# Weighing the kept exponentials in the matmul that turns them, with their sums and scaled identities on ScalarE

## What was changed

The sum of the kept exponentials and the multiplication by the reciprocals leave VectorE. ScalarE takes the exponentials of the sixteen picked values of each chunk (nine real ones and stand-ins) with a running sum, VectorE inverts the sums, and ScalarE scales four identity matrices by them. TensorE multiplies the kept exponentials by these matrices where it transposed the weights before. The diff also moves the first correlation ahead of the second row's spectrum, the statistics of row 3 ahead of the first pick, and several copies of ScalarE in the loop's last rows.

```diff
-        wts = sb1("wts", [P, C, S])
+        diag = sb1("diag", [P, C, S])
+        nine = sb1("nine", [P, C, 16])
...
             def exponentials(b):
...
                 if b:
-                    act.wait_ge(w_built, b)
+                    act.wait_ge(wt_mm, b)
                 for c in range(C):
                     a.activation(expc[:, c, :], bank[:, CORR_BANK[u], c * S:(c + 1) * S], ACT.Exp,
                                  bias=ntop[:, u, c:c + 1]).then_inc(exp_c, 1)
+
+            def weights_scaled(b):
+                u = b % 2
+                act.wait_ge(picked, PICKS * b + 2 * C + 1)
+                for c in range(C):
+                    a.activation(nine[:, c, :], top16[:, u, c, :], ACT.Exp, bias=ntop[:, u, c:c + 1],
+                                 accum_out=vsum[:, u, 0, c:c + 1]).then_inc(nine_sum, 1)
+                act.wait_ge(inv_sum, b + 1)
+                if b:
+                    act.wait_ge(wt_mm, b)
+                for c in range(C):
+                    a.activation(diag[:, c, :], ident, ACT.Copy, scale=vsum[:, u, 1, c:c + 1]).then_inc(w_scaled, 1)
...
             rows_spectrum(2)
+            act.wait_ge(rest_in, 32)
+            weights_scaled(0)
             for b in range(B):
                 weights_turned(b)
...
                 if b == 5:
                     attention_high(0)
+                if b == 6:
                     for c in range(C):
                         base_high(c)
-                if b == 6:
                     ahead_high(0, "c")
                     attention_high(1)
                     attention_high(2)
+                if b + 1 < B:
+                    weights_scaled(b + 1)
+                if b == B - 1:
                     turned_high(0, 0)
                     turned_high(1, 1)
...
                 dve.wait_ge(picked, PICKS * b + PICKS)
+                dve.wait_ge(nine_sum, C * b + C)
+                v.reciprocal(vsum[:, u, 1, :], vsum[:, u, 0, :]).then_inc(inv_sum, 1)
                 dve.wait_ge(exp_c, C * b + C)
                 v.scalar_tensor_tensor(expc[:], less[:, 1, :, 0:S], TAKEN, expc[:],
                                        ALU.is_equal, ALU.mult).then_inc(exp_kept, 1)
-                dve.wait_ge(exp_kept, b + 1)
-                v.reduce_sum(vsum[:, u, 0, :], expc[:], AX).then_inc(summed, 1)
-                dve.wait_ge(summed, 2 * b + 1)
-                v.reciprocal(vsum[:, u, 1, :], vsum[:, u, 0, :]).then_inc(summed, 1)
-                dve.wait_ge(summed, 2 * b + 2)
-                if b:
-                    dve.wait_ge(wt_mm, b)
-                v.tensor_tensor(wts[:], expc[:],
-                                vsum[:, u, 1, :].unsqueeze(2).broadcast_to([P, C, S]), ALU.mult).then_inc(w_built, 1)
...
             first_stats(2)
             first_products(0)
+            first_stats(3)
             pick_eight(0)
             first_products(1)
-            first_stats(3)
             pick_ninth(0)
...
             def weights_turned(b):
-                pe.wait_ge(w_built, b + 1)
+                pe.wait_ge(exp_kept, b + 1)
                 if b + 2 < B:
                     pe.wait_ge(x_spec_out, b + 1)
                 for c in range(C):
-                    last = t.transpose(bank[:, TURN_BANK, c * P:(c + 1) * P], wts[:, c, :], ident)
+                    pe.wait_ge(w_scaled, C * b + c + 1)
+                    last = mm(bank[:, TURN_BANK, c * P:(c + 1) * P], expc[:, c, :], diag[:, c, :])
                 last.then_inc(wt_mm, 1)
...
             context_spectra(1)
+            pe.wait_ge(rest_in, 32)
+            correlate(0)
             rows_spectrum(1)
...
-            pe.wait_ge(rest_in, 32)
-            correlate(0)
             context_spectra(2)
```

More of the change, by code:

```diff
@@ L219, in flamingo_kernel @@
         exp_kept = sem("exp_kept")
-        exp_c, summed, w_built = (sem(n) for n in ("exp_c", "summed", "w_built"))
+        exp_c, nine_sum, inv_sum, w_scaled = (sem(n) for n in ("exp_c", "nine_sum", "inv_sum", "w_scaled"))
         wt_mm, wt_out, we_mm, wo_mm, inv_mm = (sem(n) for n in ("wt_mm", "wt_out", "we_mm", "wo_mm", "inv_mm"))
```

## The computation

```python
qf = jnp.fft.fft(q, axis=2)
kf = jnp.fft.fft(k, axis=2)
corr = jnp.fft.ifft(qf * jnp.conj(kf), axis=2).real
topk = int(C * np.log(L))                      # 9
w, idx = jax.lax.top_k(corr.transpose(0, 1, 3, 2), topk)
w = jax.nn.softmax(w, axis=-1)
pos = jnp.arange(L)[:, None]
out = jnp.zeros_like(v)
for i in range(topk):
    g = jnp.minimum(idx[:, :, None, :, i] + pos, L - 1)
    out = out + w[:, :, None, :, i] * jnp.take_along_axis(v, g, axis=2)
```

## The kernel as it stood

| | |
|---|---|
| time, median of 3 runs (lowest to highest) | 470.78 us (463.72 to 470.89) |
| profiled execution: time, span | 466.43 us, 464.6 us |
| granted TensorE clock, share of full speed | 0.985 |
| busy: TensorE products / weight loads | 420.0 us (90%) / 327.5 us (71%) |
| busy: VectorE | 268.6 us (58%) |
| busy: ScalarE | 138.3 us (30%) |
| busy: GpSimd | 130.6 us (28%) |
| chain that ended last | PE 62%, DVE 21%, issue 8%, ACT 4%, DMA 3%, SP's queue 2%, POOL 1% |

### Its profile

How to read it: one execution, slowest core, us unless ns; L and a number is a source line. 1 busy time by engine, 2 the same in 40 slices (tenths; PEclk the granted TensorE clock), 3 DMA queues, 4 the chain that set the end, 5 groups by cost and what they waited for, 6 DMA issues and landing times.

```text
span 464.6 us, 6760 instructions
## 1 busy us (share of the span) xinstructions
PE 420.0 (90%) x2320; PEld 327.5 (71%) x2320; DVE 268.6 (58%) x800; ACT 138.3 (30%) x278; POOL 130.6 (28%) x170
## 2 busy tenths in 40 slices
PE   5776998988899779899999989999999999899996
PEld 2443654445598667788889878787878888678884
DVE  3699799999786763533553445445454243464442
ACT  3544455442244302422242323122231221111010
POOL 2463754549354315888400000000000000000000
PEclk9999999989999997999999999999999999999999
DMA  5797112201142416363503041200200000000001
GB/s 199 226 362 212 35 51 75 63 0 62 57 134 90 130 38 214 120 210 120 193 28 121 29 151 45 55 27 28 76 1 22 5 24 0 24 1 20 5 23 47
DMA packets 21986, 38.55 MB, mean 83 GB/s; under 512 B 5800, under 2 KB 9640, under 8 KB 21056
## 3 DMA queue, kind: packets, MB, share of 16 engines
q1 hardware_dynamic: 19888, 31.10, 20.8%
q0 software_dynamic: 1776, 6.95, 4.3%
q10 hardware_dynamic: 288, 0.07, 0.1%
HBM read 25.29 MB, written 8.39 MB: 72 GB/s over the span
## 4 chain that ended last, share of the span: by engine, by line
PE 62%; DVE 21%; issue 8%; ACT 4%; DMA 3%; SPq 2%; POOL 1%; DVEq 0%; ACTq 0%
PE bank L1240 58%; PE bank L1250 3%; DVE less L899 1%; DVE mx L1037 1%; DVE cT L854 1%; DVE delay_terms L928 1%; DVE qp L854 1%; DVE less L886 1%; ACT qp L622 1%; DVE expc L902 1%; DMA q_turn<-qp 1%; DVE vsum L905 1%; DVE top L893 1%; DVE wts L911 1%; SPq L440 1%
## 5 line engine op out<-in xcount | busy, mean ns | idle before, releaser
L1037 DVE TENSOR_REDUCE mx<-bank 128x4 f32<-128x512 f32 x64 | 43.7, 689 | 62.4 <-PE bank L1240 62.2
L1240 PEld LDWEIGHTS bank<-vx,ET 128*128 128x128 f32 x512 | 67.3, 192 | 4.4
L802 ACT ACTIVATE ET<-bank 128x512 f32<-128x512 f32 x64 | 38.1, 596 | 106.1 <-PE bank L1240 106.1
L1240 PE MATMUL bank<-vx,ET 128*128 128x119 f32 x512 | 67.0, 272 | 0.0
L498 POOL TENSOR_TENSOR var_eps<-mv,eps 128x1 f32<-128x1 f32 x8 | 1.5, 190 | 196.5 <-DVE mv L850 196.5
L1240 PE MATMUL bank<-never,ident_bf 128*128 128x512 bf16 x128 | 50.6, 395 | 6.8 <-DVE mx L1037 5.9
L1240 PE MATMUL bank<-MA,qp 128*128 128x512 f32 x192 | 49.3, 402 | 1.7 <-DVE X L1128 1.7
L1240 PE MATMUL bank<-MB,WQ 128*128 128x512 f32 x192 | 48.7, 402 | 1.7 <-DVE WQ L854 1.5
L1240 PEld LDWEIGHTS bank<-MB,WQ 128*128 128x128 f32 x192 | 35.0, 188 | 10.2 <-DVE WQ L854 3.0
L1240 PEld LDWEIGHTS bank<-MA,qp 128*128 128x128 f32 x192 | 34.6, 188 | 9.0 <-DVE X L1128 2.5
L1240 PE MATMUL bank<-qst,kst 100*128 100x512 f32 x64 | 38.3, 598 | 0.0
(11 more groups left out here) (147 smaller groups left out, 733.0 us busy)
## 6 DMA issues: line engine op xcount, KB each, us to landing
qst<-q_turn SPq DMA_DIRECT2D x96, 64.0 KB, 2.0
q_turn<-qp SPq DMA_DIRECT2D x4, 1024.0 KB, 4.2
kst<-k_turn SPq DMA_DIRECT2D x96, 32.0 KB, 1.8
ctx_s<-in_ctx SPq DMA_DIRECT2D x8, 256.0 KB, 2.9
X<-in_x SPq DMA_DIRECT2D x8, 256.0 KB, 3.5
spectra<-spectra SPq DMA_DIRECT2D x16, 128.0 KB, 2.4
ctx_s<-in_ctx_turned SPq DMA_DIRECT2D x8, 256.0 KB, 2.7
k_turn<-kp SPq DMA_DIRECT2D x4, 512.0 KB, 2.8
```

The lines of the kernel that those rows point to most:

```text
L802: a.activation(ET[:, s % 4, :, :], bank[:, LESS_RING[s % 2], :], ACT.Exp, scale=DH ** -0.5).then_inc(probs, 1)
L1037: v.reduce_max(mx[:, b % 2, :, r, 2 * half:2 * half + 2].rearrange("p e j -> p j e"), max_bank(b, n).rearrange("p (j e s) -> p j e s", j=2 ...
L1240: return t.matmul(o, l, r, start=start, stop=stop)
```

## Forecast, written ahead of the run

VectorE was taken to pace the delay loop, TensorE the later part. Seven periods' 7 us, less up to 2.5 us, plus about 1 us, was summed to 5 to 7 us: 463.5 us beside 470.78, 8 in 10 within 457.0 to 470.0.

## Measured

The kernel now needs 1.2% more time.

The kernel became slower: 471.45 us (median of 20 runs, 467.73 to 477.56) against 465.66 us (20 runs, 463.72 to 471.64), a ratio of 1.012, 95% interval 1.0099 to 1.014. The profiled execution took 472.4 us, its span 470.6 us.

A forecast was written before the change was run, and what follows sets the result against it.

The forecast's parts named there:

- VectorE sets the pace, and the change takes 1.4 us of each period off it; TensorE is then nearly as tight: Delay loop: VectorE busy 11.55 of 12 us loses about 1.4 us per period; 1.0 us gained in each of about seven.
- The new start saves about 1 us: Start of the kernel: the new order of the work there was to save about 1 us.
- The loop's end gives back up to 2.5 us: Near the loop's end: four folded-weight copies on ScalarE precede the context copies, delaying GpSimd's split and key products up to 2.5 us.
- The later part, bound by TensorE, carries the gain to the end: Later part of the kernel: bound by TensorE, it should carry the net gain of 5 to 7 us to the end.
- The strongest way to a slower kernel: Every period: ScalarE starts sums late, VectorE waits 2 us, late weights on top: 476 us; slower by over 2% given 0.06.

## Looking back

### Why the prediction was wrong

The main cause of the slower time is the order of ScalarE's last copies, which the same diff changed. Two groups moved: four copies of the folded weight went one row later, ahead of the context copies, and two copies of the turned rows went behind the last turned weights. With these two moves alone, in the kernel before, it took 473.74 us instead of 465.50. With both undone in the changed kernel it took 464.85 us instead of 471.45. What is left of the change then, the new arithmetic with the new start, is level with the kernel before (464.85 against 465.50 us, ratio 0.9987, interval 0.996 to 1.0013) and not 5 to 7 us faster. The new arithmetic by itself was not run.

The forecast of 463.5 us also stood on a loose base. Its terms (7 us, less up to 2.5, plus 1) come to 5.5 to 8 us and not to 5 to 7, and the 470.78 us beside it were the median of three runs; over 20 runs the kernel before took 465.66 us.

Point by point:

- **VectorE sets the pace, and the change takes 1.4 us of each period off it; TensorE is then nearly as tight.** Right for a period, too high for the loop. The three rows from row 3 to row 6 took 32.07 instead of 35.69 us, 1.2 us each, and TensorE was then busy for 12.00 of 12 us. The four float32 products took 1.05 us (put at 1.0) and VectorE's wait for the sums 0.20 to 0.28 us in the rows between the first and the last (put at 0 to 0.3). But seven such periods were counted, 7 us and 1 us more for the start: at row 3 the changed kernel was 0.68 us ahead, at row 6 4.3 us.
- **The new start saves about 1 us.** Right in sign, probably low in size: with the old start put back alone the changed kernel took 475.59 us (four runs, 472.41 to 478.98), 4.1 us more. In the two traces TensorE's wait for the copies at 40 us is 3.21 us with the new start and 6.13 with the old. The two parts of the start were not tried apart.
- **The loop's end gives back up to 2.5 us.** This is the step that failed first. The stretch from row 6's turned weights to the first feed-forward product grew by 5.1 us, from 16.21 to 21.35 us. The prediction counted only the copies of the folded weight: with them alone put back the stretch was 17.44 us and the time 468.16 us. It overlooked the other move. With both groups put back the stretch was 15.23 us, so by these executions, one for each kernel, the copies of the folded weight cost 4.0 us (19.20 us with only the other group put back) instead of up to 2.5, and the copies of the turned rows, counted at nothing, 2.2 us. ScalarE works through its list in order, so copies that were ready at 98.5 us stood from 103.8 to 110.5 us behind a copy that waited for TensorE; VectorE, in order as well, idled 7.81 us, and its 4 us of work (low parts, residual sum, norm, keys) began only at 111.6 us; TensorE, whose products had ended at 113.5 us, stood still for 2.82 us until it was done. With the copies of the turned rows alone put back the wait was 0.45 us and the time 468.77 us.
- **The later part, bound by TensorE, carries the gain to the end.** It failed too, and not by the moves alone. From the first feed-forward product to the end it took 354.3 instead of 349.1 us, and with both moves undone still 352.4 us. TensorE's granted clock stood at half in more places: summed over stretches of 2 us from 116 to 460 us (one at 0.50 counts 1 us), it was short of full by 3.4 us before, 8.5 us after and 6.8 us with both moves undone. If TensorE had work throughout, an estimate, that costs 5.1 and 3.4 us more than before, and this part grew by 5.2 and 3.3 us.

Most of it lies at one place. At the same transpose of TensorE (265.56 us before, 265.79 after, 259.54 with both moves undone) the kernel after was only 0.2 us behind the kernel before, and the one with both moves undone 6.0 us ahead. There ScalarE waits for a store of queries to land, and TensorE for what follows from it. TensorE's timeline behind that wait and at the next common wait, in the kernel before, the kernel after, and the one with both moves undone:

```profile
277.67 1.08 PE L1240 MATMUL bank<-WR,qp 128*128 128x128 f32 x8 [1.30 <-DVE qp L854]
...
315.56 1.66 PE L1240 MATMUL bank<-MA,qp 128*128 128x512 f32 x6 [0.85 <-DVE X L1128]
```

```profile
278.96 1.81 PE L1251 MATMUL bank<-WR,qp 128*128 128x128 f32 x8 [2.30 <-DVE qp L872]
...
320.02 1.65 PE L1251 MATMUL bank<-MA,qp 128*128 128x512 f32 x6 [0.84 <-DVE X L1139]
```

```profile
273.51 1.91 PE L1251 MATMUL bank<-WR,qp 128*128 128x128 f32 x8 [3.11 <-DVE qp L872]
...
314.35 1.66 PE L1251 MATMUL bank<-MA,qp 128*128 128x512 f32 x6 [0.85 <-DVE X L1139]
```

From that transpose to the second line of each pair the kernel after loses 4.2 us to the kernel before, the one with both moves undone 4.8 us. All six profiled executions with the new arithmetic, whatever the order of the copies or of the start, wait 2.09 to 3.21 us here, and in all six the clock falls to half behind the wait. The two without it, the kernel before and the one with the two moves alone, wait 1.30 and 1.18 us and keep the full clock. So in these eight executions the loss goes with the new arithmetic, and it takes back about what the loop gained. Why the store lands later beside it is not shown.

A smaller place, in the kernel after, is a wait of 1.6 us for VectorE's low parts of the context, which both kernels have. TensorE's timeline there, first in the kernel before, then after: the same twelve products take 1.69 and 2.53 us.

```profile
127.56 1.69 PE L1240 MATMUL bank<-cT,WK 128*128 128x256 f32 x12 [1.61 <-DVE cT L854]
```

```profile
128.41 2.53 PE L1251 MATMUL bank<-cT,WK 128*128 128x256 f32 x12 [1.62 <-DVE cT L872]
```

Busy time in stretches of 2 us around it, before and then after; the third number from the right is the granted clock, full (2.4 GHz) before and half (1.2 GHz) after:

```profile
128.00:130.00 2.00, 2.00 (x20) 2.00 (x19) 1.91 (x7) 0.00 (x0) 0.78 (x3) 1.00 0.26 72
130.00:132.00 2.00, 2.00 (x18) 1.97 (x18) 1.51 (x2) 0.08 (x1) 2.00 (x3) 1.00 0.25 76
```

```profile
128.00:130.00 2.00, 1.59 (x9) 1.59 (x10) 1.92 (x7) 0.00 (x0) 0.01 (x1) 0.73 0.33 70
130.00:132.00 2.00, 2.00 (x12) 2.00 (x11) 2.00 (x3) 0.00 (x0) 1.92 (x3) 0.50 0.27 75
```

Over 36 runs of the kernel before and 20 of the kernel after, the median of the mean granted clock was 0.989 and 0.978. Within one kernel a lower clock goes with several us: the kernel before itself takes 463.7 to 465.1 us in its runs at 0.992 and above, and 467.0 to 470.2 us in the four at 0.977 and 0.978. At 0.978 the median of the changed kernel is 471.9 us, 2.9 us above the median of those four (469.05 us). So of the 5.8 us measured about half would be the serial end less what the loop gained, and about half go with the clock. That is an estimate from few runs, and a wait can lengthen the time and lower the clock at once. The loop's end seems to have a share in the clock as well: with the two moves alone the median is 0.978, with both undone 0.982.

The strongest way to a slower kernel that the prediction named, VectorE waiting 2 us in every row for ScalarE's sums, did not happen: in the profiled execution the wait was 1.31 us in the first row, 0.82 us in the last and 0.20 to 0.28 us in those between.

Left open: why the clock falls after a wait of 1.6 us in one execution and not in another with the same wait, and why the store of queries lands later with the new arithmetic. With both moves undone it took 6.1 us from its issue to the end of ScalarE's wait for it, in the kernel before 4.3 us. No kernel was run to change that store.

### What to carry to other kernels

When a diff moves work onto an engine that takes its list in order, read the list around it: an item that waits for another engine holds up everything behind it, ready or not, and what it holds up can be another engine's critical work. Judge such moves by the last row, where nothing overlaps them, and measure them apart from the arithmetic. A gain of 1.2 us in each of three rows is lost in one drained row if TensorE stands still there for 3 us and its clock falls. And follow a lead to the end of the span: here a longer wait and a lower clock 150 us behind the loop took it back.

### What the runs showed of the hardware

A sum that an exponential gives beside its result is an instruction of its own on ScalarE. In the kernel after:

```profile
59.31 0.29 ACT L661 ACTIVATE nine<-top,ntop 128x16 f32<-128x16 f32 x1
59.51 0.18 ACT L661 ACTIVATION_READ_ACCUMULATOR nine<-top,ntop 128x1 f32 x1
```

With it, the four exponentials of 128 x 16 took 1.27 us from the first start to the last end (100.89 to 102.16 us), longer than four of 128 x 128 without a sum (1.14 us).

TensorE's clock fell to half after the gap of 3.09 us at the loop's end: in stretches of 2 us from 102 us on it was 1.00, 0.76, 0.50 and 0.89, and the key products that take 1.68 us at full clock took 2.89 us. The Trainium skill, TensorE: Matmul & The Clock Gate, What's actually happening, says that the throttled state is the default and that activity releases it; this trace agrees, the half clock came behind a standstill and went while products ran.
